# A graph network's last product stage and its final residual pass: x read earlier into the place of the sums, and the pass done in place in groups of four tiles

**Profile.** How to read it: one execution, slowest core, us unless ns; L and a number is a source line. 1 busy time by engine, 2 the same in 40 slices (tenths; PEclk the granted TensorE clock), 3 DMA queues, 4 the chain that set the end, 5 groups by cost and what they waited for, 6 DMA issues and landing times.

```text
span 1610.7 us, 30805 instructions
## 1 busy us (share of the span) xinstructions
PE 1140.8 (71%) x6235; PEld 865.5 (54%) x6235; DVE 915.6 (57%) x2206; ACT 491.4 (31%) x833; POOL 870.6 (54%) x1092
## 2 busy tenths in 40 slices
PE   7865386796796777976977896789778899950000
PEld 7643133765666656656656665766577676730000
DVE  6644676454463454544654564346543366658997
ACT  5332220433333223323323333333234333320110
POOL 1754201555456356455556465646567566658885
PEclk9655568898897898888989998999999999985555
DMA  0940001614416226135136225522266512249997
GB/s 12 363 166 2 2 1 41 182 59 151 130 72 197 71 97 203 53 130 158 59 126 190 77 78 180 172 77 76 99 199 189 150 72 78 78 152 357 392 395 290
DMA packets 98950, 224.52 MB, mean 139 GB/s; under 512 B 15408, under 2 KB 15408, under 8 KB 98880
## 3 DMA queue, kind: packets, MB, share of 16 engines
q0 software_dynamic: 34432, 104.72, 21.4%
q1 hardware_dynamic: 64448, 119.06, 20.2%
HBM read 137.91 MB, written 85.82 MB: 139 GB/s over the span
## 4 chain that ended last, share of the span: by engine, by line
PE 54%; POOL 13%; issue 10%; DMA 10%; DVE 6%; ACT 3%; ACTq 2%; DVEq 1%; POOLq 1%; SPq 0%
PE ps_y L1256 12%; PE ps_y L1257 10%; PE ps_y L1261 10%; PE ps_a L1236 8%; DMA rows<-h_rows,slot 7%; POOL agg_t L518 5%; POOL rows L460 5%; PE ps_y L1252 4%; POOL agg_t L525 3%; PE ps_a L1151 2%; DVE agg_t L640 2%; ACT agg_t L1005 2%; PE ps_a L1217 1%; DMA w_raw<-in_bs 1%; PE ps_y L1170 1%
## 5 line engine op out<-in xcount | busy, mean ns | idle before, releaser
L1236 PE MATMUL ps_a<-sel,rows 128*128 128x128 f32 x2560 | 368.4, 301 | 182.7 <-DMA rows<-h_rows,slot 120.3
L1236 PEld LDWEIGHTS ps_a<-sel,rows 128*128 128x128 f32 x2560 | 337.6, 211 | 215.1 <-issue 212.3
L468 POOL TENSOR_TENSOR s_lo<-agg_t,s_hi 128x512 fp32r<-128x512 f32 x168 | 217.3, 1295 | 297.0 <-ACT s_hi L1047 297.0
L460 POOL DMA_INDIRECT rows<-h_rows,slot x290 | 278.8, 961 | 152.1 <-issue 111.7
L1042 ACT ACTIVATE agg_t<-ps_a 128x508 f32 x320 | 190.7, 596 | 388.3 <-PE ps_a L1236 367.6
L1256 PE MATMUL ps_y<-w_hi,s_hi 128*128 128x512 f32 x672 | 288.3, 429 | 10.1 <-ACT s_hi L1047 10.1
L815 DVE TENSOR_SCALAR sel<-iota,by_tile 128x128 f32<-128x128 f32 x344 | 123.8, 364 | 285.9 <-PE ps_a L1236 208.5
L1257 PE MATMUL ps_y<-w_lo,s_hi 128*128 128x512 f32 x672 | 270.5, 403 | 0.0
L888 DVE BATCH_NORM_STATS2 small<-ps_y 128x6 f32<-128x512 f32 x168 | 117.4, 699 | 172.1 <-PE ps_y L1261 171.0
L1261 PE MATMUL ps_y<-w_hi,s_lo 128*128 128x512 f32 x672 | 184.5, 397 | 0.0
L1256 PEld LDWEIGHTS ps_y<-w_hi,s_hi 128*128 128x128 f32 x672 | 129.6, 193 | 75.3 <-issue 52.5
(11 more groups left out here) (204 smaller groups left out, 1311.8 us busy)
## 6 DMA issues: line engine op xcount, KB each, us to landing
h_rows<-rows SPq DMA_DIRECT2D x168, 256.0 KB, 2.0
h_rows<-agg_t SPq DMA_DIRECT2D x1, 20480.0 KB, 59.2
agg_t<-in_x SPq DMA_DIRECT2D x78, 256.0 KB, 5.8
out<-agg_t SPq DMA_DIRECT2D x78, 256.0 KB, 5.4
w_raw<-in_Ws SPq DMA_DIRECT2D x32, 256.0 KB, 3.0
rows<-h_rows,slot POOLq DMA_INDIRECT x290, 3.7
rows<-in_ln_g SPq DMA_DIRECT2D x8, 256.0 KB, 3.7
rows<-in_ln_b SPq DMA_DIRECT2D x8, 256.0 KB, 4.5
```

Of the source, the lines that this page charges most:

```text
L460: g.indirect_dma_start(out=rows[:, k, :], out_offset=None, in_=table[:, :], in_offset=bass.IndirectOffsetOnAxis(ap=slot[:, k:k + 1], axis=0))\
L468: g.tensor_tensor(s_lo[:, k, :, :], agg_t[:, :, bass.ds(c * P, P)], s_hi[:, k, :, :].bitcast(f32), ALU.subtract).then_inc(lo_ok, 1)
L1236: m = mm(ps_a[k % GS][:, b, :], rows[:, k, b * P:(b + 1) * P], sel[:, k % GS, :], start=True, stop=True)
```

**Old kernel.**

| | us |
|---|---|
| median of 3 executions (lowest to highest) | 1611.01 (1607.53 to 1611.39) |
| the profiled execution's own time / its span | 1612.99 / 1610.7 |
| busy in the span: PE / DVE / ACT / POOL | 1140.8 / 915.6 / 491.4 / 870.6 |
| last matmul of the last product stage ends | about 1430 |
| last h store has landed, GpSimd goes on | 1436 |
| first gather of the final pass / first addition | 1437.25 / 1443.84 |
| last gather starts / last addition starts | 1588.86 / 1600.10 |
| last result starts / end | 1603.45 / 1610.7 |
| VectorE's time from one tile's addition to the next, 1593 to 1600 | 1.78 |

**Task.**

```python
# x (10000, 512) f32; src, dst (10000,) edges, dst sorted; 8 layers of 512 x 512
def layer(h, params):                       # n = 10000 nodes
    W, b, g, beta = params
    h = h * norm_out
    agg = segment_sum(h[src], dst, num_segments=n)
    agg = agg * norm_in
    out = agg @ W + b
    out = layer_norm(out, g, beta)
    return gelu(out, approximate=False)

h = scan(layer, x, (Ws, bs, ln_g, ln_b))    # 8 layers
r = x + h
return (r - mean(r)) / sqrt(var(r) + 1e-5)  # over the 512 columns
```

**Patch.**

- The final pass has no buffers of its own. x is read in quads (four tiles, 1 MB, one transfer) straight into `agg_t`, quad q at columns 512q to 512q + 511 of its four blocks. Quads that the last layer's sums don't reach are read when that layer's product stage begins; each other quad once the low parts of its four column tiles are made; the last three tiles once GpSimd is through with the stage. Two new numbers, made in setup, say how many quads the sums reach.
- In the last product stage the h tiles are stored by ScalarE instead of the sync engine, each behind a wait for its Gelu.
- GpSimd gathers into `rows` (8 slots) with the indices of `idx_f` directly, and raises four tiles' variances to -0.5 in one instruction. ScalarE adds EPS for four tiles at once.
- VectorE adds in place, takes the statistics, and makes one shift, -mean * rstd, per four tiles. ScalarE makes the result in place, rstd * row + shift. All results are stored by the sync engine. The loops of the pass are written out.

```diff
@@ -218,14 +219,16 @@
         Space.at = after
         assert Space.at <= KB * PADDED, Space.at
 
-        Space.at = 0
-        xs = part([P, FS, D])
-        hf = part([P, FS, D])
-        of = part([P, FS, D])
-        slot2 = part([P, 2 * FS], i32)
+        GX = 4
+        Space.at = (GX - 1) * PADDED + (NR // GX - 1) * D
         f_stats, f_mean = part([P, FS, 6]), part([P, FS, 2])
-        f_var, f_rstd = part([P, FS]), part([P, FS])
-
+        f_var, f_rstd, f_shift = part([P, FS]), part([P, FS]), part([P, FS])
+        assert GX == KB and Space.at <= KB * PADDED
+
+        def final_rows(t, n):
+
+            at = t // GX * D
+            return agg_t[0:n, t % GX, at:at + D]
 
         hot_ok = sem("one_hots_made")
         hist_ok = sem("histograms_done")
@@ -325,7 +327,8 @@
 
         FULL = N // P
         TAIL = N - FULL * P
-        FLOOP = FULL // FS * FS
+        QUADS = NR // GX
+        TILES = [(t, P if t < FULL else TAIL) for t in range(FULL + 1)]
 
 
         @block.sync
@@ -360,50 +363,43 @@
                 sp.dma_start(bet, ln_b[L, :].partition_broadcast(P)).then_inc(gb_in, 16)
                 if L + 1 < LAYERS:
                     counts = layer_counts(sp, L + 1)
-                with sp.Fori(0, pairs) as pair:
...
+                if L + 1 < LAYERS:
+                    with sp.Fori(0, pairs) as pair:
+                        c = pair * 2
+                        for k in range(2):
+                            j = base + c
+                            sp.wait_ge(h_ok, done(j + k + 1))
+                            sp.sem_inc(sp_tick, 1)
+                            sp.dma_start(hbuf[bass.ds((c + k) * P, P), :], made[k])\
+                              .then_inc(h_st[k], 16)
+
+
+            spare = sp.value_load(quads_t[0:1, 0:1], min_val=0, max_val=QUADS - 2)
+            late = sp.value_load(quads_t[0:1, 1:2], min_val=0, max_val=GX * (QUADS - 1) - 1)
+
+            def load(q):
+                sp.dma_start(agg_t[:, :, bass.ds(q * D, D)],
+                             x[bass.ds(q * D, D), :].rearrange("(k p) n -> p k n", p=P)).then_inc(x_in, 16)
+
+            sp.wait_ge(lo_ok, done(base + late + 1))
             sp.sem_inc(sp_tick, 1)
-
...
+            with sp.Fori(spare, QUADS - 1) as q:
+                load(q)
+            with sp.Fori(0, spare) as q:
+                sp.wait_ge(lo_ok, done(base + q * GX + GX))
                 sp.sem_inc(sp_tick, 1)
-                sp.dma_start(out[bass.ds((t + k) * P, n), :], of[0:n, k, :])\
...
+                load(q)
+            sp.wait_ge(lo_ok, done(base + pairs * 2 + 2))
+            sp.sem_inc(sp_tick, 1)
+            at = (QUADS - 1) * D
+            for k in range(FULL % GX):
+                sp.dma_start(agg_t[:, k, at:at + D], x[at + k * P:at + k * P + P, :]).then_inc(x_in, 16)
+            sp.dma_start(final_rows(FULL, TAIL), x[FULL * P:N, :]).then_inc(x_in, 16)
+
+            for t, n in TILES:
+                sp.wait_ge(f_o, t + 1)
+                sp.dma_start(out[t * P:t * P + n, :], final_rows(t, n)).then_inc(o_st, 16)
+            sp.wait_ge(o_st, 16 * len(TILES))
 
 
 
@@ -411,7 +407,7 @@
         @block.gpsimd
         def _(pool):
             g = nc.gpsimd
-            for s in (rs_ok, var_ok, cp_idx, lo_ok):
+            for s in (rs_ok, var_ok, lo_ok):
                 pool.sem_inc(s, PRIME)
 
             g.iota(ramp, pattern=[[1, P], [0, G]], base=0, channel_multiplier=0,
@@ -502,61 +498,31 @@
                 if L + 1 < LAYERS:
                     counts = layer_counts(pool, L + 1)
                 w_stage(pairs, pb)
+            g.engine_nop().then_inc(lo_ok, 2)
             stored(all_tiles(pool))
-            IDX1 = 0
...
+
+            def gather(t, n):
+                if t >= FS:
+                    pool.wait_ge(f_sum, t - FS + 1)
+                g.indirect_dma_start(out=rows[0:n, t % FS, :], out_offset=None, in_=hbuf[:, :],
+                                     in_offset=bass.IndirectOffsetOnAxis(ap=idx_f[0:n, t:t + 1], axis=0))\
+                 .then_inc(hf_in[t % FS], 16)
+
+            for t, n in TILES[0:FS]:
+                gather(t, n)
+            for q in range(QUADS):
+                for t, n in TILES[q * GX + FS:q * GX + FS + GX]:
+                    gather(t, n)
+                own = slice(q % 2 * GX, q % 2 * GX + len(TILES[q * GX:q * GX + GX]))
+                pool.wait_ge(f_ve, q + 1)
+                g.tensor_tensor(f_rstd[:, own], f_var[:, own], mhalf[:, :].to_broadcast([P, own.stop - own.start]),
+                                ALU.pow).then_inc(f_rs, 1)
 
 
         @block.vector
         def _(dve):
             v = nc.vector
-            for s in (w_ok, b_ok, mv_ok, t_ok, u_ok, edge_ok, st_ok, f_sum, f_st, f_mv, f_o):
+            for s in (w_ok, b_ok, mv_ok, t_ok, u_ok, edge_ok, st_ok):
                 dve.sem_inc(s, PRIME)
             steps = [0]
 
@@ -750,6 +716,13 @@
                 link(v.tensor_tensor(base[:, :], lay_f[:, 2 + n, :], lay_f[:, n, :], ALU.subtract))
                 link(v.tensor_scalar(own[:, :], lay_f[:, n, :], float(-least), None, ALU.add))
 
+            link(v.tensor_scalar(cnt_f[:, 0:1], lay_f[:, 0, LAYERS - 1:LAYERS], 1.0, None, ALU.add))
+            link(v.tensor_copy(cnt_i[:, 0:1], cnt_f[:, 0:1]))
+            link(v.tensor_scalar(cnt_i[:, 0:1], cnt_i[:, 0:1], 1, None, ALU.logical_shift_right))
+            link(v.tensor_scalar(quads_t[:, 0:1], cnt_i[:, 0:1], float(QUADS - 2), None, ALU.min))
+            link(v.tensor_scalar(quads_t[:, 1:2], cnt_i[:, 0:1], QUADS - 2 + 0.5, float(GX * (QUADS - 1) - 1),
+                                 ALU.is_gt, ALU.mult))
+
             for k in range(FLY):
                 dve.wait_ge(dg_in[k], 16 * (NE // FLY))
             link(v.tensor_tensor(deg_e, deg_e, dtab[:, :, 0], ALU.mult))
@@ -929,59 +902,38 @@
                 w_stage(L, pairs, pb)
 
 
-            def width(n):
...
+            def add(t, n):
+                dve.wait_ge(hf_in[t % FS], 16 * (t // FS + 1))
+                own = final_rows(t, n)
+                v.tensor_tensor(own, own, rows[0:n, t % FS, :], ALU.add).then_inc(f_sum, 1)
+
+            def spread(t, n):
+                dve.wait_ge(f_sum, t + 1)
+                v.bn_stats(f_stats[0:n, t % FS, :], final_rows(t, n)).then_inc(f_st, 1)
+
+            def mean(t, n):
+                dve.wait_ge(f_st, t + 1)
+                v.bn_aggr(f_mean[0:n, t % FS, :], f_stats[0:n, t % FS, :]).then_inc(f_mv, 1)
+
+            def shift(q):
+                own = slice(q % 2 * GX, q % 2 * GX + len(TILES[q * GX:q * GX + GX]))
+                dve.wait_ge(f_rs, q + 1)
+                v.scalar_tensor_tensor(f_shift[:, own], f_mean[:, own, 0], -1.0, f_rstd[:, own],
+                                       ALU.mult, ALU.mult).then_inc(f_sh, 1)
+
+            dve.wait_ge(x_in, 16 * (QUADS - 1 + FULL % GX + 1))
+            add(*TILES[0])
+            for t, n in TILES:
+                if t < FULL:
+                    add(*TILES[t + 1])
+                if t > 0:
+                    mean(*TILES[t - 1])
+                spread(t, n)
+                if t % GX == GX - 1 and t > GX:
+                    shift(t // GX - 1)
+            mean(*TILES[FULL])
+            shift(QUADS - 2)
+            shift(QUADS - 1)
 
 
         @block.scalar
@@ -1046,10 +998,13 @@
                 hold(y_ok, done(j - 1))
                 a.activation(s_hi[:, k, :, :], agg_t[:, :, bass.ds(c * P, P)], ACT.Copy).then_inc(hi_ok, 1)
 
-            def gelu(j, j_pair, k):
+            def gelu(j, j_pair, k, last, at):
                 hold(u_ok, done(j + 1))
                 hold(h_st[k], j_pair * 8 + 16)
                 a.activation(made[k], ps_t[k], ACT.Gelu).then_inc(h_ok, 1)
+                if last:
+                    hold(h_ok, done(j + 1))
+                    act.dma_start(hbuf[at, :], made[k]).then_inc(h_st[k], 16)
 
             def w_stage(L, pairs, its, pb, ib):
                 base, nb = pb * 2, pairs * 2
@@ -1063,10 +1018,11 @@
                     for k in range(2):
                         j = base + c
                         high(j + k + 3, c + k + 3, 1 - k)
-                        gelu(j + k, j, k)
+                        gelu(j + k, j, k, L + 1 == LAYERS, bass.ds((c + k) * P, P))
                 high(base + nb - 1, nb - 1, 1)
                 for n in range(4, 0, -1):
-                    gelu(base + nb - n, base + nb - n - n % 2, n % 2)
+                    gelu(base + nb - n, base + nb - n - n % 2, n % 2, L + 1 == LAYERS,
+                         bass.ds((nb - n) * P, P))
 
             counts = layer_counts(act, 0)
             for L in range(LAYERS):
@@ -1077,17 +1033,24 @@
                 w_stage(L, pairs, its, pb, ib)
 
 
-            act.sem_inc(f_ve, PRIME)
...
+            def add_eps(q):
+                last = min(q * GX + GX, len(TILES))
+                own = slice(q % 2 * GX, q % 2 * GX + last - q * GX)
+                act.wait_ge(f_mv, last)
```

(58 more changed lines are left out.)

**Effect.** The kernel now needs 1.7% less time.

| | before | after |
|---|---|---|
| median of 4 executions (lowest to highest), us | 1610.54 (1607.53 to 1611.39) | 1582.55 (1576.3 to 1587.07) |
| ratio after / before, 95% interval | | 0.983 (0.981 to 0.9849) |
| profiled execution's own time / span, us | 1612.99 / 1610.7 | 1576.3 / 1574.5 |
| last bias matmul of the last product stage to first gather of the pass, us | 10.7 | 11.7 |
| first gather to last gather of the pass, us | 151.6 | 123.6 |

The profiled execution is the fastest of the four. Its pass, from the first gather to the end, takes 140.2 us instead of 173.5, 33.3 us less; the medians differ by 28.0. The lengths of the pass are therefore compared, beside the whole times.

The account below looks back on a forecast made before the run. GpSimd was taken to bound the final pass, just ahead of DMA and VectorE. First gather at 1437, start-up 2, gathers 111, waits 3, then landing 4, sum 2, shift and results 5, end 4: about 1568 us, range 1554 to 1583.

Parts of the forecast that it names:

- The DMA engines' part of the pass: In the final pass, the DMA engines would move the remaining 41 MB at 405 GB/s, taking 101 us.
- GpSimd's powers: In the final pass, about 17 powers on GpSimd at 0.6 to 0.8 us each would take 10 to 14 us.
- GpSimd sets the pace: In the final pass, GpSimd (99 us for 79 gathers, plus powers) would be the limit, just ahead of DMA and VectorE.
- First to last gather: In the final pass: start-up 2, gathers 111, mutual waits 3 us, with the last gather issued near 1553 us.
- The tail behind it: After the last gather: landing 4, sum and statistics 2, shift and seven ScalarE results 5, last store and end 4 us.
- VectorE at about 1.3 us per tile, not the limit: In the final pass, VectorE's time per tile would fall from 1.78 to about 1.3 us, 105 us in all.
- The product stage would lose 0 to 3 us: In the last layer's product stage, taking in 20.5 MB of x reads would cost 0 to 3 us.
- The way to a slower time: Product stage: ScalarE's gelu waits and store issues stretch 44 tiles by over 1.4 us each, 62 us; about 1628 us; slower 0.03.
- The start at 1437 us: The final pass's first gather would come at 1437 us.

**Why the time fell by 28 us and not by 43.**

**The main cause of the outcome.** The final pass, not the product stage, got shorter: from 173.5 to 140.2 us in the profiled executions. It was held before by two things of the same size, GpSimd's instructions and the DMA engines' bytes, and the change lightened both at once: x left the pass (61 MB became 41) and the powers were made by fours. Each undone alone took the gain away: with x read in the pass again the kernel took 1618.75 us (1.0042 of before), with one power per tile 1607.31 us (0.9965), against 1582.55 with both (0.983). After the change the two limits again stand at the same height, about 1.59 us per tile on GpSimd and 1.56 us on DMA, and that is why the fall stopped at 28 us. With the powers left out the time stayed (ratio to before 0.982), with the stores left out too (0.9846), and with both left out it fell to 1561.28 us (0.9695).

The change took a third thing out of the way, VectorE's result of 544 ns per tile. No run put it back. VectorE needed 1.78 us per tile before, where nothing else held it, which lies above the new pace of 1.58; so the gain probably needed this part too, but that is argued and not shown.

Point by point:

- *The DMA engines' part of the pass: "41 MB at 405 GB/s, 101 us."* This step failed. 405 GB/s was a rate of the old mix, a third each of x reads, gathers and stores. Without x the full DMA engines carried 309 to 327 GB/s, which makes 125 to 133 us of 41 MB. The gathers became dearer per byte (2.65 to 3.33 us of 16 engines per MB; the stores stayed at 2.61). The list of rows has to do with it: in the kernel without powers, a regular list that names each row once, in place of the kernel's own, brought 391 instead of 309 GB/s, and 1560.68 instead of 1584.09 us (ratios 0.9707 and 0.982). Whether this is the price of the row shared by all nodes without an incoming edge or of the list's irregularity is open; the price rises along the pass, as the shared row comes up more often (3.06, then 3.96 us per MB), which speaks for the shared row. So I had DMA 10 us below GpSimd, and it stood level.
- *GpSimd's powers: "about 17 powers at 0.6 to 0.8 us, 10 to 14 us."* This term was mis-sized. A power of four columns took 1.09 us plus 0.19 us to the next instruction; the 17 that lie before the last gather took 22 us. I took the cost of an instruction to hold for four columns; one column is 0.56 to 0.63 us, and each further one about 0.16. Either miss alone would have kept the pass near its length: with no power at all the time stayed because of DMA, and with half of the bytes gone it stayed because of GpSimd.
- *GpSimd sets the pace.* True, but only as one of two. First to last gather was forecast at 116 us and took 123.6; the powers, with 22 us instead of 10 to 14, cover this miss. The tail behind it was forecast at 15 us and took 16.6; that held.
- *VectorE at about 1.3 us per tile, not the limit.* Held: it was busy 67.09 of 80 us, and nearly full only once the powers and either the stores or the dear list were gone (77.01 and 78.29 of 80); there it took about 1.4 us per tile from first to last addition.
- *The product stage would lose 0 to 3 us.* Held. DMA was at 0.96 in its first 20 us, TensorE busy throughout; its bias matmuls (one for each tile) span 147.4 us against 148.7 before, and from the last of them to the first gather it is 11.7 us instead of 10.7. The way to a slower time, the gelus and stores on ScalarE stretching each tile, did not happen (its 62 us on top of 1568 are 1630, not the 1628 that I wrote).
- *The start at 1437 us.* The profiled execution began the pass at 1434.3 us and is 6 us faster than the median; five other kernels with the same last product stage began it at 1438.1 to 1442.9 us. This spread lies ahead of what the change touches in time, and one profile of before can't say whether the new kernel is later there by an us or two. With it the forecast 1568 us stands against 1574.5 (span) and 1582.55 (median).

The Trainium skill (GPSIMD Engine Reference, section 3.1) puts an elementwise operation of two inputs on GpSimd, measured on an add, at about 2.6 cycles per element; at the 1.2 GHz of the same section that is, as an estimate, 2 ns for a further column. The power's 0.16 us per further column is far above that, and the measurement decides.

**What to carry to other kernels.**

When two resources stand at the same height, a part that lightens one is worth nothing alone: compute the time per tile of each engine and of DMA, and look at the second highest before forecasting. A rate in GB/s read from a full stretch belongs to the mix of streams in it; work out the price per megabyte of each queue, and if a stream is taken away expect the others' price to change. A batched instruction is to be costed at its new width, not at its old.

**What the runs showed of the hardware.**

- With the DMA engines full, what a gather costs them depends on its list of rows: 3.55 us of 16 engines per MB with the kernel's list (one row named over and over, the others irregular) against 2.68 with a regular list that names each row once, with equal bytes beside the same kind of stores. Which of the two properties costs this is open.
- With little other traffic the lists cost the same: 3.44 for randomly drawn rows of x without a shared row, 3.45 for the regular list at the start of the pass, 3.41 for the kernel's list with no stores at all. So the regular list is cheaper next to other traffic than alone.
- Beside x reads the kernel's list cost only 2.65 in the kernel before and 2.81 with x read in the pass again. Why it is cheaper there than beside stores alone is open.
- When GpSimd issues gathers faster than DMA can take them, the plain stores are what waits: without the powers a store landed after 13.5 us, against 5.0 in the changed kernel, and the last gather was followed by 30 us instead of 16.6. The Trainium skill (DMA: Bandwidth & Descriptors, Queues, rings and completion order) says that a DMA engine takes turns between the queues packet by packet; the traces don't show the turns, only that the gathers' queue held two thirds of the engines' time there.
- A power on GpSimd took 0.55 us for one column (one power per tile) and 1.05 for four (the changed kernel) at the median, on the same 128 partitions.
- The instruction that issues a gather of 128 rows took 0.98 us in the mean without the powers, 1.04 in the changed kernel and 1.14 in the two kernels in which GpSimd alone set the pace (one power per tile, and no stores). Over 79 gathers that is 13 us from the lowest to the highest; the reason is open.
